# Looking up two of eight tiles' far stalks on TensorE instead of gathering them

### What does this kernel compute?

```python
def _L1_gnn_ref(x, edge_index, W_r, b_r, W_o, b_o):
    x_stalk = x @ W_r + b_r                    # 12500 x 4
    src, dst = (edge_index[0], edge_index[1])  # 200000 each
    diff = x_stalk[dst] - x_stalk[src]
    out = jnp.zeros_like(x_stalk)
    out = out.at[dst].add(diff)
    out = out.at[src].add(-diff)
    out = out @ W_o + b_o
    return jax.nn.gelu(out, approximate=False)
```

### What was edited?

Of the eight tiles of a group the first two are no longer gathered. For these, TensorE turns the destination's one-hot matrix (two float32 transposes at the end of the period two groups ahead), ScalarE copies the turned matrices to SBUF as bf16, TensorE multiplies each by all 98 blocks of stalks in three bf16 parts (six products of 392 columns, after the third tile of the period one group ahead), VectorE masks each result by the block's number and sums over the blocks. The parts of the stalks are laid out with the blocks innermost. The gathers of the other six tiles stay as they are.

```diff
--- before.py
+++ after.py
@@ -1371,8 +1371,7 @@
 
 
 
-
-
+    LOOKED = 2
     rec = k.sb("rec", [P, 3, G, REC])
     far = k.sb("far", [P, 3, G, STALK])
     dst_at = k.sb("dst_at", [P, G], I32)
@@ -1383,8 +1382,8 @@
     hot = k.sb("hot", [P, 3, G, P], BF16)
     hotT = k.sb("hotT", [P, 3, G, P], BF16)
     ident_bf = k.sb("ident_bf", [P, P], BF16)
-    stalk_parts = k.sb("stalk_parts", [P, NB, 3, STALK], BF16)
-    stalk_left = k.sb("stalk_left", [P, NB, STALK])
+    stalk_parts = k.sb("stalk_parts", [P, 3, STALK, NB], BF16)
+    stalk_left = k.sb("stalk_left", [P, STALK, NB])
     near = k.sb("near", [P, G, STALK])
     left = k.sb("left", [P, G, STALK])
     parts = k.sb("parts", [P, 3, G, 3, STALK], BF16)
@@ -1392,11 +1391,15 @@
     differs = k.sb("differs", [P, 3, G, STALK])
     opposed = k.sb("opposed", [P, G, STALK])
     zero_mat = k.sb("zero_mat", [P, P])
+    dstT = k.sb("dstT", [P, 2, LOOKED, P], BF16)
+    chosen = k.sb("chosen", [P, LOOKED, STALK, NB])
     placed = k.sb("placed", [P, G, NB, STALK])
     hotT_ps = k.ps("hotT_ps", [P, G, P], BF16)
     near_ps = k.ps("near_ps", [P, 512])
     near_parts = near_ps[:, 0:G * 3 * STALK].rearrange("p (t n s) -> p t n s", t=G, n=3)
     flow_ps = k.ps("flow_ps", [P, NB, STALK])
+    dstT_ps = k.ps("dstT_ps", [P, 4, P])
+    rows_ps = [k.ps(f"rows_ps{u}", [P, STALK, NB]) for u in range(LOOKED)]
     cleared = k.sem("cleared")
     rec_in = [k.sem(f"rec_in{s}") for s in range(3)]
     gathered = [k.sem(f"gathered{s}") for s in range(3)]
@@ -1409,6 +1412,11 @@
     dst_step = k.sem("dst_step")
     dst_distance = k.sem("dst_distance")
     dst_hot_ready = k.sem("dst_hot_ready")
+    dst_turned = k.sem("dst_turned")
+    dst_copied = k.sem("dst_copied")
+    rows_read = k.sem("rows_read")
+    row_chosen = k.sem("row_chosen")
+    far_found = k.sem("far_found")
     near_ready = k.sem("near_ready")
     near_step = k.sem("near_step")
     differ_ready = k.sem("differ_ready")
@@ -1441,7 +1449,7 @@
                 if not (isinstance(turn.g, int) and turn.g < 3):
                     pool.wait_ge(differ_ready, turn.g - 2)
                     pool.sem_inc(pool_turn)
-                for t in range(G):
+                for t in range(LOOKED, G):
                     nc.gpsimd.indirect_dma_start(far[:, turn.slot, t], None, stalks_dram[:, :],
                                                  bass.IndirectOffsetOnAxis(ap=rec[:, turn.slot, t, DST:DST + 1].bitcast(I32), axis=0)).then_inc(gathered[turn.slot], 16)
             walk(pool, 0, GROUPS - 1, GROUPS, gather)
@@ -1476,29 +1484,33 @@
                     dst_one_hots(then)
                     act.wait_ge(hot_turned, then.g + 1)
                     nc.scalar.activation(hotT[:, then.slot], hotT_ps[:, :, :], ACT.Copy).then_inc(hot_copied, 1)
+                    act.wait_ge(dst_turned, then.g + 1)
+                    need(act, rows_read, LOOKED * (then.g - 1))
+                    nc.scalar.activation(dstT[:, then.r % 2], dstT_ps[:, 0:LOOKED], ACT.Copy).then_inc(dst_copied, 1)
             walk(act, -2, GROUPS - 3, GROUPS, step)
 
         @block.vector
         def _(dve):
             nc.vector.memset(zero_mat[:, :], 0.0).then_inc(cleared, 1)
             nc.vector.tensor_copy(ident_bf[:, :], c["ident"][:, :]).then_inc(cleared, 1)
-            nc.vector.tensor_copy(stalk_parts[:, :, 0], stalk[:, :, :]).then_inc(cleared, 1)
+            nc.vector.tensor_copy(stalk_parts[:, 0], stalk[:, :, :].rearrange("p b s -> p s b")).then_inc(cleared, 1)
             dve.wait_ge(cleared, 3)
-            nc.vector.tensor_tensor(stalk_left[:, :, :], stalk[:, :, :], stalk_parts[:, :, 0], ALU.subtract).then_inc(cleared, 1)
+            nc.vector.tensor_tensor(stalk_left[:, :, :], stalk[:, :, :].rearrange("p b s -> p s b"), stalk_parts[:, 0], ALU.subtract).then_inc(cleared, 1)
             dve.wait_ge(cleared, 4)
-            nc.vector.tensor_copy(stalk_parts[:, :, 1], stalk_left[:, :, :]).then_inc(cleared, 1)
+            nc.vector.tensor_copy(stalk_parts[:, 1], stalk_left[:, :, :]).then_inc(cleared, 1)
             dve.wait_ge(cleared, 5)
-            nc.vector.tensor_tensor(stalk_parts[:, :, 2], stalk_left[:, :, :], stalk_parts[:, :, 1], ALU.subtract).then_inc(cleared, 1)
+            nc.vector.tensor_tensor(stalk_parts[:, 2], stalk_left[:, :, :], stalk_parts[:, 1], ALU.subtract).then_inc(cleared, 1)
 
             def step(turn, inside):
-                g, then = turn.g, turn.after(2)
+                g, after, then = turn.g, turn.after(1), turn.after(2)
                 if inside(0):
                     dve.wait_ge(near_ready, g + 1)
 
                     need(dve, opposed_ready, g)
                     nc.vector.tensor_reduce(near[:, :, :], near_parts.rearrange("p t n s -> p t s n"), AX.X, ALU.add).then_inc(near_step, 1)
                     dve.wait_ge(near_step, g + 1)
-                    dve.wait_ge(gathered[turn.slot], 16 * G * turn.used)
+                    dve.wait_ge(gathered[turn.slot], 16 * (G - LOOKED) * turn.used)
+                    dve.wait_ge(far_found, g + 1)
                     nc.vector.tensor_tensor(differs[:, turn.slot], far[:, turn.slot], near[:, :, :], ALU.subtract).then_inc(differ_ready, 1)
                 if inside(2):
 
@@ -1515,7 +1527,8 @@
                 if inside(0):
                     dve.wait_ge(differ_ready, g + 1)
                     dve.wait_ge(dst_step, 4 * (g + 1))
-                    for t in range(G):
+                for t in range(G):
+                    if inside(0):
 
                         need(dve, tile_into, G * (g - 1) + t + 1)
                         nc.vector.scalar_tensor_tensor(placed[:, t], spread(c["row"][:, 0:NB], STALK), of[:, turn.slot, t:t + 1],
@@ -1538,6 +1551,17 @@
                         elif t == 5:
                             dve.wait_ge(part_step, 3 * g + 3)
                             nc.vector.tensor_tensor(parts[:, turn.slot, :, 2], left[:, :, :], parts[:, turn.slot, :, 1], ALU.subtract).then_inc(parts_ready, 1)
+                    if inside(1):
+
+                        if t == G - 3:
+                            need(dve, far_found, after.g)
+                            for u in range(LOOKED):
+                                dve.wait_ge(rows_read, LOOKED * after.g + u + 1)
+                                nc.vector.scalar_tensor_tensor(chosen[:, u], over(c["row"][:, 0:NB], STALK), of[:, after.slot, u:u + 1],
+                                                               rows_ps[u][:, :, :], ALU.is_equal, ALU.mult).then_inc(row_chosen, 1)
+                        elif t == G - 2:
+                            dve.wait_ge(row_chosen, LOOKED * (after.g + 1))
+                            nc.vector.tensor_reduce(far[:, after.slot, 0:LOOKED], chosen[:, :, :, :], AX.X, ALU.add).then_inc(far_found, 1)
             walk(dve, -2, GROUPS - 1, GROUPS, step)
             dve.wait_ge(all_into, 1)
             nc.vector.tensor_copy(flow[:, :, :], flow_ps[:, :, :]).then_inc(cleared, 1)
@@ -1556,6 +1580,13 @@
                             pe.wait_ge(dst_hot_ready, g + 1)
                         pe.wait_ge(placed_ready, G * g + t + 1)
                         nc.tensor.matmul(flow_ps[:, :, :], dst_hot[:, turn.slot, t], placed[:, t], start=False, stop=False).then_inc(tile_into, 1)
+                    if inside(1) and t == 2:
+                        pe.wait_ge(dst_copied, g + 2)
+                        need(pe, row_chosen, LOOKED * (g + 1))
+                        for u in range(LOOKED):
+                            for n in range(3):
+                                last = nc.tensor.matmul(rows_ps[u][:, :, :], dstT[:, after.r % 2, u], stalk_parts[:, n], start=(n == 0), stop=(n == 2))
+                            last.then_inc(rows_read, 1)
                     if inside(1) and t < 4:
                         if t == 0:
 
@@ -1564,8 +1595,8 @@
 
                             need(pe, near_step, g + 1)
                         for u in (2 * t, 2 * t + 1):
-                            last = nc.tensor.matmul(near_parts[:, u].rearrange("p n s -> p (n s)"), hotT[:, after.slot, u],
-                                                    stalk_parts[:, bass.ds(next_blocks[u], 1), :, :].rearrange("p a n s -> p (a n s)"), start=True, stop=True)
+                            last = nc.tensor.matmul(near_parts[:, u], hotT[:, after.slot, u],
+                                                    stalk_parts[:, :, :, bass.ds(next_blocks[u], 1)].rearrange("p n s a -> p n (s a)"), start=True, stop=True)
                         if t == 3:
                             last.then_inc(near_ready, 1)
                     if inside(0) and t == 5:
@@ -1579,6 +1610,11 @@
                             last = nc.tensor.transpose(hotT_ps[:, u], hot[:, then.slot, u], ident_bf[:, :])
                         if t == G - 1:
                             last.then_inc(hot_turned, 1)
+                            pe.wait_ge(dst_hot_ready, g + 3)
+                            need(pe, dst_copied, g + 2)
```

(3 more changed lines are left out.)

### What does the profiler show before the change?

The page is one execution under the profiler, slowest core; times in us unless marked ns, Lnnn a source line. Parts: engine busy times, 40 slices in busy tenths (PEclk is TensorE's granted clock), DMA queues, the critical chain, the costliest instruction groups (busy, mean ns, idle before and its releaser), DMA issues. The chain is left out here.

```text
span 7646.6 us, 188957 instructions
## 1 busy us (share of the span) xinstructions
PE 6389.2 (84%) x42178; PEld 4727.1 (62%) x42179; DVE 5558.0 (73%) x21205; ACT 4250.4 (56%) x12514; POOL 4914.2 (64%) x4908
## 2 busy tenths in 40 slices
PE   5777777777766999999999999997888888888885
PEld 4556556555555777777777777776444444444443
DVE  9877777777767888888888888887555555555555
ACT  0233333333334566666666566654777777777776
POOL 0477777777774566666666566650777777777771
PEclk6787787778778999999999999995888888888887
DMA  4111111111114555555555556573000000000012
GB/s 149 29 38 39 39 38 38 38 38 39 39 34 138 162 163 166 164 167 168 164 167 166 160 165 168 164 154 71 15 14 14 14 14 14 14 14 14 14 14 70
DMA packets 649325, 628.14 MB, mean 82 GB/s; under 512 B 185752, under 2 KB 564735, under 8 KB 649088
## 3 DMA queue, kind: packets, MB, share of 16 engines
q0 software_dynamic: 209792, 355.68, 19.0%
q1 hardware_dynamic: 411072, 244.55, 11.2%
q10 hardware_dynamic: 28224, 25.70, 1.0%
HBM read 535.48 MB, written 89.91 MB: 82 GB/s over the span
## 5 line engine op out<-in xcount | busy, mean ns | idle before, releaser
L801 POOL DMA_INDIRECT attend_kv<-kv_dram,attend_rec x1664 | 1718.0, 1032 | 1144.8 <-PE attend_sum_ps L1084 638.4
L1445 POOL DMA_INDIRECT diffuse_far<-stalks_dram,diffuse_rec x1664 | 1651.8, 993 | 692.0 <-issue 505.6
L592 POOL DMA_INDIRECT records_dram<-sort_rec,sort_row x1564 | 1540.9, 985 | 525.3 <-issue 467.4
L1558 PE MATMUL diffuse_flow_ps<-diffuse_placed,diffuse_dst_hot 128*128 128x392 f32 x3328 | 1648.8, 612 | 208.5 <-DVE diffuse_placed L1521 207.8
L1084 PE MATMUL attend_sum_ps<-attend_kv,attend_hot 128*128 128x272 f32 x3328 | 1120.2, 423 | 109.7 <-DVE attend_kv L934 94.4
L577 ACT ACTIVATE sort_table<-sort_table_ps 128x98 f32<-128x98 f32 x1568 | 399.4, 255 | 1311.9 <-PE sort_table_ps L536 1228.7
L1521 DVE SCALAR_TENSOR_TENSOR diffuse_placed<-all_row,diffuse_of,diffuse_differs 128x392 f32<-128x392 f32 x1664 | 998.2, 620 | 0.1
L500 PE MATMUL sort_other_ps<-all_ident,sort_src_f 128*128 128x128 f32 x1568 | 580.5, 370 | 454.9 <-DVE sort_junk_r L459 444.4
L955 DVE TENSOR_TENSOR all_sums<-all_sums,attend_sum_ps 128x272 f32 x1664 | 718.6, 432 | 245.6 <-PE attend_sum_ps L1084 237.6
L539 PE MATMUL sort_first_ps<-sort_table,sort_hot_pT 128*128 128x98 f32 x3136 | 869.5, 368 | 0.1
L1558 PEld LDWEIGHTS diffuse_flow_ps<-diffuse_placed,diffuse_dst_hot 128*128 128x128 f32 x3328 | 571.8, 216 | 232.9 <-DVE diffuse_placed L1521 210.1
(11 more groups left out here) (225 smaller groups left out, 14223.8 us busy)
## 6 DMA issues: line engine op xcount, KB each, us to landing
attend_q<-queries_dram SPq DMA_DIRECT2D x1664, 64.0 KB
attend_kv<-kv_dram,attend_rec POOLq DMA_INDIRECT x1664
diffuse_far<-stalks_dram,diffuse_rec POOLq DMA_INDIRECT x1664
records_dram<-count_blank SPq DMA_DIRECT2D x32, 806.0 KB, 17.6
attend_rec<-records_dram SPq DMA_DIRECT2D x208, 124.0 KB, 3.2
diffuse_rec<-records_dram SPq DMA_DIRECT2D x208, 124.0 KB
records_dram<-sort_rec,sort_row POOLq DMA_INDIRECT x1564
kv_dram<-sort_kv ACTq DMA_DIRECT2D x98, 192.0 KB
```

The source lines that it names most:

```text
L592: nc.gpsimd.indirect_dma_start(rec_dram[:, :], bass.IndirectOffsetOnAxis(ap=row[0:parts, h, j:j + 1], axis=0), rec[0:parts, h, j], None).t ...
L801: nc.gpsimd.indirect_dma_start(kv[:, turn.slot, t, 0:DH + DIM], None, kv_dram[:, :], bass.IndirectOffsetOnAxis(ap=rec[:, turn.slot, t, DST ...
L1445: nc.gpsimd.indirect_dma_start(far[:, turn.slot, t], None, stalks_dram[:, :], bass.IndirectOffsetOnAxis(ap=rec[:, turn.slot, t, DST:DST + ...
L1558: nc.tensor.matmul(flow_ps[:, :, :], dst_hot[:, turn.slot, t], placed[:, t], start=False, stop=False).then_inc(tile_into, 1)
```

### How long did it take before?

| what | value |
|---|---|
| time, median of 3 runs | 7651.11 us (7650.64 to 7652.59) |
| profiled execution: time / span | 7648.35 us / 7646.6 us |
| busy over the whole span: PE, DVE, ACT, POOL | 84%, 73%, 56%, 64% |
| mean granted TensorE clock of the profiled execution | 0.864 of full |
| gathers of far stalks | 1664, 993 ns each on POOL |

### Did it help?

The kernel now needs 0.51% less time.

The changed kernel takes 7608.25 us (median of four runs, 7605.04 to 7633.16) against 7651.85 us for the kernel before: a ratio of 0.9949, 95% interval 0.9937 to 0.9961. It is faster, by 0.5%, where 3.3% was forecast, and lies above the range. The profiled execution is the slowest of the four (7633.16 us); its diffusion, from the first load of records to the last, is 2103.5 us long against 2133.8 us before; in this execution it also starts 18 us later (5357.8 us against 5339.8 us), so that the whole shows less of the gain than the diffusion.

A forecast was written before the change was run, and what follows sets the result against it. TensorE was to bound the diffusion: 7.3 us plus 1.6 us of lookup, about 8.9 us, with waiting 9.15 us a period; 1.2 us saved 207 times is 250 us, so 7400 us was forecast, range 7325 to 7520.

The forecast's parts named there:

- GpSimd sets the period before, and two gathers fewer take it off the path: Diffusion: eight gathers make 10.37 us a group; six leave GpSimd 7.8 us, so another engine takes over.
- TensorE, fed without a gap, needs 7.3 us of its own, without the lookup: Diffusion group at full clock: eight tiles at 0.8 us plus 0.86 us for the 24 closing products.
- The lookup costs TensorE 1.6 us: Added per group: six bf16 products at 0.18 us, 1.1 us together, and two float32 transposes of some 0.25 us each.
- The busiest engine's sum, 8.9 us, plus a quarter of a microsecond for waiting, is the period of 9.15 us: Diffusion period: TensorE needs about 8.9 us; three engines within a microsecond cost some waiting, giving 9.15 us.
- ScalarE, at a sum of 8.1 us, and VectorE, at 7.8 us: Busy time a group: ScalarE 7.8 us plus a 0.3 us copy; VectorE 5.7 us plus two 0.62 us masks, 0.9 us sum.
- TensorE's clock stays high: Diffusion: with TensorE hardly idle its clock was expected to stay high, against a mean granted clock of 0.86 before.

### Why was the prediction wrong?

**The main cause.** The change took GpSimd out of the way but left two late waits in TensorE's program right in front of the 24 closing products of each group (the small ones that add the opposed differences): a new one for ScalarE's second one-hot matrix of a group, which the two new transposes need, and an old one, now late, for VectorE's last spread (the last tile's differences laid out over the blocks), which now stood behind the masks and the sum of the lookup. TensorE's issue side does the register arithmetic for the closing products (the place of each tile's block) only when it is past the last of these waits, and then needs 2.65 us to their end. The end of the closing products frees ScalarE's one-hot slot and lets the next lookup start, so both waits close a loop of 9.7 us a group, and the two loops are equally long. With half-clock spells (stretches at half of TensorE's clock) on top, a group took 10.26 us against 10.37 before and the 9.15 that was forecast: 0.58 us of the 1.11 us missing stand in the groups at full clock, 0.53 us in the spells. Taking off ScalarE's wait alone, by moving the transposes behind the closing products, left 9.75 us and 7614 us. Where VectorE's last spread came early and ScalarE's wait stayed (the block-number loads left out, or moved behind the lookup products), it was 9.7 us again and 7554 us. Taking off both, by moving the transposes behind the closing products and the masks behind the last spread, brought 9.33 us and 7476 us, with hardly a spell left (1 of 42 groups, against 10 of 39). The masks' move by itself was not run. That ScalarE waits for the closing products is seen only in the runs with the loads out of the way (0.91 us in one group); in the changed kernel its copy of the turned matrices ends within 0.1 us of them and hides that wait.

Point by point:

- *GpSimd sets the period before, and two gathers fewer take it off the path.* Right. With six gathers and no lookup at all the kernel took 7230 us (ratio 0.9464), and in the changed kernel GpSimd waited 113 of 400 us for records.
- *TensorE, fed without a gap, needs 7.3 us of its own, without the lookup.* Undersized. The step took the pitch of the middle tiles for all eight. With six gathers and nothing in place of the other two, a group took 8.20 us at full clock: 0.9 us goes into a hole behind the first tile, where two loads of block numbers into TensorE's registers stand. The trace of the kernel before already had that hole, 1.72 us between the starts of the first two tiles instead of 0.8:

```profile
6216.92 0.92 PE L1558 MATMUL diffuse_flow_ps<-diffuse_placed,diffuse_dst_hot 128*128 128x392 f32 x2
...
6218.64 0.92 PE L1558 MATMUL diffuse_flow_ps<-diffuse_placed,diffuse_dst_hot 128*128 128x392 f32 x2
```

- *The lookup costs TensorE 1.6 us.* Oversized: with the hole kept and both late waits off, a group took 9.33 us, 1.13 us over the 8.20 us without lookup; the two transposes took 0.23 us together (6212.17 to 6212.40 in the changed kernel) where 0.5 was put. The two errors cancel in part; the sum of 8.9 us should have been 9.3, already more than the 9.15 forecast for the whole period.
- *The busiest engine's sum, 8.9 us, plus a quarter of a microsecond for waiting, is the period of 9.15 us.* This is the step that failed: at full clock the period was 9.73 us, with the spells 10.26 us. ScalarE, at a sum of 8.1 us, and VectorE, at 7.8 us, were added up as if each ran in its own lane. What counted was the order in TensorE's program: the loop over ScalarE's one-hots (7 us) and the 2.65 us is 9.7 us, although TensorE's own sum, hole included, is 9.33 us and the other engines' sums are smaller.
- *TensorE's clock stays high.* Half right: it rose from 0.86 to 0.96, and the spells left cost 0.5 us a group on average (10.26 against 9.73), a price that the forecast did not have in its sum. In the run with both late waits off it was 1.00.

So the direction that was forecast was right and the size was not: some 44 us instead of 250. That the gain was there to be had is shown by the run in which the transposes stand behind the closing products and the block-number loads behind the lookup products: 7301 us, 0.9545 of the kernel before, with the same lookup and nothing left out. Of these two moves alone, the loads' gave 7554 us and the transposes' 7614 us, against 7608 us for the change as it was.

What stays open is what starts a half-clock spell. The run with both late waits off has the same hole and a clock of 1.00, so the hole alone doesn't, and the two runs without the hole kept spells (11 and 14 of 40 groups). Nor is it a long stop of TensorE: its longest idle time between 6000 and 6400 us was 0.46 us both in the changed kernel and in the run with both waits off. No run separates it further.

### What carries over to other kernels?

When work moves from one engine to another, don't stop at the sums of busy time: write down for each new wait what stands behind it in the waiting engine's program, and follow that round to the wait again; the period can't be shorter than the longest such loop. Put a wait on a late result behind the many small instructions with register addresses, not in front of them; here, with both late waits out of the way, the 24 products took 0.86 to 0.89 us instead of 1.2. When one fix gives nothing, look whether a second wait ended within a tenth of a microsecond of the first (here 6210.84 and 6210.91): two equal loops must be cut together.

### What did the runs show of the hardware?

Register arithmetic of TensorE's program did not run ahead past a semaphore wait in front of it: it started 0.1 us or less behind the wait's end in the changed kernel (6211.0 against 6210.91) and with the transposes moved (6214.6 against 6214.59). The Trainium skill, page "Perfetto Trace Analysis", section "Sequencer Loop", says that the sequencer pushes engine instructions into a queue, where they wait for semaphores, and starts control instructions itself, in microcode. The rows of register operations on TensorE's issue side agree with the second; that the sequencer goes on past a wait in front of it is not what these rows show. The 24 small products with their weight loads and register arithmetic took 2.0 to 2.3 us when issued without lead and 0.86 us with it (2.09 us in the group shown is 87 ns a product, 0.86 us is 36 ns). A load of a block number into a register took 0.30 us.
